# Value products of a head group in one piece instead of four quarters, in a two-layer graph attention kernel

**Profile.** How to read it: one execution, slowest core, us unless ns; L and a number is a source line. 1 busy time by engine, 2 the same in 40 slices (tenths; PEclk the granted TensorE clock), 3 DMA queues, 4 the chain that set the end, 5 groups by cost and what they waited for, 6 DMA issues and landing times.

```text
span 5684.5 us, 120248 instructions
## 1 busy us (share of the span) xinstructions
PE 5278.4 (93%) x43020; PEld 4050.3 (71%) x43020; DVE 3175.1 (56%) x5986; ACT 2960.9 (52%) x5607; POOL 1199.3 (21%) x1343
## 2 busy tenths in 40 slices
PE   3999989999899998999989999899998999989999
PEld 2678766787667776677766777668776687766876
DVE  2554755547455484545845458454583546835467
ACT  2443854438444384444834448344583445834357
POOL 1022410224102241023300233002330023300232
PEclk9999999999899998999989999899998999989999
DMA  8122140231402314023140231402304023140231
GB/s 278 35 103 63 48 102 22 99 77 35 104 20 99 84 34 98 20 99 84 36 100 20 95 84 37 99 20 95 91 31 102 16 95 91 40 93 16 95 97 49
DMA packets 132219, 413.00 MB, mean 73 GB/s; under 512 B 24576, under 2 KB 47744, under 8 KB 128000
## 3 DMA queue, kind: packets, MB, share of 16 engines
q1 hardware_dynamic: 111536, 349.18, 20.4%
q0 software_dynamic: 20048, 55.61, 4.4%
HBM read 236.01 MB, written 30.28 MB: 47 GB/s over the span
## 4 chain that ended last, share of the span: by engine, by line
issue 41%; PE 41%; SPq 5%; DMA 5%; POOL 4%; DVE 3%; ACT 1%; DVEq 0%; POOLq 0%; ACTq 0%
PE ps L996 10%; PE ps L985 7%; PE ps L1029 7%; PE ps L915 5%; PE ps L917 5%; PE ps L916 5%; SPq L346 5%; DMA arena<-stg 3%; POOL O L625 1%; DVE O L381 1%; DMA A<-in_adj 1%; POOL stat L399 1%; POOL maskt L663 1%; DMA arena<-O 1%; PE ps L1003 1%
## 5 line engine op out<-in xcount | busy, mean ns | idle before, releaser
L858 DVE CUSTOM_DVE_ANT_0 T<-ps,A 128x1024 f32<-128x1024 f32 x1184 | 1449.3, 1224 | 1166.5 <-PE ps L987 894.8
L765 ACT ACTIVATE T<-T,nmax 128x1024 f32<-128x1024 f32 x1280 | 1478.4, 1155 | 108.5 <-DVE nmax L858 108.5
L996 PE MATMUL ps<-ident,T 128*128 128x128 f32 x10240 | 1394.2, 280 | 16.4 <-ACT PT L754 9.1
L996 PEld LDWEIGHTS ps<-ident,T 128*128 128x128 f32 x10240 | 1181.7, 143 | 264.3 <-issue 92.4
L754 ACT COPY PT<-ps 128x512 f32<-128x512 f32 x1280 | 750.6, 586 | 1175.9 <-PE ps L996 1171.6
L985 PE MATMUL ps<-arena 96*128 96x512 f32 x2560 | 1116.1, 486 | 144.9 <-DMA arena<-stg 125.6
L1029 PE MATMUL ps<-PT,V 128*48 128x128 f32 (+1 forms) x20480 | 1002.2, 279 | 0.0
L1029 PEld LDWEIGHTS ps<-PT,V 128*48 128x48 f32 (+1 forms) x20480 | 735.6, 115 | 166.7 <-issue 154.5
L985 PEld LDWEIGHTS ps<-arena 96*128 96x128 f32 x2560 | 441.5, 196 | 490.7 <-issue 420.9
L870 DVE COPY PT<-ps 128x512 f32<-128x512 f32 x1024 | 702.7, 686 | 84.2 <-PE ps L996 80.2
L987 PE MATMUL ps<-arena 48*128 48x512 f32 x1024 | 536.4, 524 | 0.0
(11 more groups left out here) (97 smaller groups left out, 6634.9 us busy)
## 6 DMA issues: line engine op xcount, KB each, us to landing
arena<-split_ff SPq DMA_DIRECT2D x96, 768.0 KB, 15.2
A<-in_adj SPq DMA_DIRECT2D x120, 512.0 KB, 3.6
arena<-stg SPq DMA_DIRECT2D x336, 128.0 KB, 5.9
wqk<-split_qk SPq DMA_DIRECT2D x100, 384.0 KB, 5.7
arena<-stg SPq DMA_DIRECT2D x152, 192.0 KB, 6.8
arena<-stg POOLq DMA_DIRECT2D x224, 128.0 KB, 5.4
wv<-split_v SPq DMA_DIRECT2D x17, 1152.0 KB, 8.6
arena<-stg POOLq DMA_DIRECT2D x88, 192.0 KB, 6.0
```

What stands on the lines that cost most here:

```text
L765: nc.scalar.activation(T[:, s % TS, :], T[:, s % TS, :], ACT.Exp, bias=nmax[:, t, h:h + 1], scale=-1.0, accum_out=rsum[:, t, h:h + 1]).the ...
L858: nc.vector.tensor_tensor_reduce(T[:, s % TS, :].rearrange("p (a n) -> p a n", a=2), ps[:, 2 * (s % 2):2 * (s % 2) + 2, :], adj_rows(l, t) ...
L996: mm = pe.transpose(ps[:, 4 + part, k * P:(k + 1) * P], T[:, i % TS, kk * P:(kk + 1) * P], ident[:])
```

**Timings so far.**

| what | value |
|---|---|
| median of 3 runs | 5687.02 us (5683.65 to 5688.78) |
| the profiled execution | 5684.5 us |
| TensorE matmul busy | 5278.4 us (93%) |
| TensorE weight load busy | 4050.3 us (71%) |
| VectorE busy | 3175.1 us (56%) |
| ScalarE busy | 2960.9 us (52%) |
| in 600 to 700 us, second layer's attention: TensorE, VectorE, ScalarE busy | 100.0, 82.7, 88.2 us |
| exponential of a step, ScalarE | 1155 ns each |
| copy of bank 4, ScalarE | 586 ns each |
| copy of bank 5, VectorE | 686 ns each |
| mask and maximum, VectorE | 1224 ns each |

**Reference program.**

```python
# layer 0: 8 heads of 48, bias adj, output projection, feed-forward of 1536, RMS norms, layer norm
# layer 1: 12 heads of 32
q, k, v = (split_heads(x @ W + b) for W, b in ...)
scores = einsum('bhqd,bhkd->bhqk', q, k) / sqrt(32)
scores = scores + beta * adj[:, None]
scores = where(adj[:, None] > 0, scores, -9e15)
probs = softmax(scores, axis=-1)
out = einsum('bhqk,bhkd->bhqd', probs, v)
x = layernorm(x + merge_heads(out))
```

**Patch.** In the second layer the 32 matmuls of a group's value products are issued together in the step whose number is divisible by four, behind that step's transposes. Before, a quarter of them (two key tiles for four heads) stood in each of four steps. The signal that the products are complete comes in the first of the four steps instead of the last. The first layer, whose groups are of two heads, is untouched.

```diff
-PV_PARTS = (1, 4)
+PV_PARTS = (1, 1)
```

**Effect.** Slower: a run takes 1.7% more time than it did.

The kernel went from 5687.9 us to 5786.1 us (medians of 4 runs each). The ratio is 1.0169, with a 95% interval of 1.0154 to 1.0183: slower by 98 us, some 12 us in each of the 8 batches. The granted clock was 0.962 over the span before and 0.961 after, so the clock is no part of it.

What follows compares the result with a forecast made beforehand. TensorE sets the pace before; after, ScalarE's chain between bursts makes a group 8.9 us, 9.1 on average, against about 8.6. Half a microsecond more in 23 groups of 8 batches, about 90 us, gives 5775 us, between 5715 and 5820.

Steps and rivals of the forecast that it cites:

- The chain of terms: Second layer's attention, one group: 0.64 to ScalarE's copy, 2.10 + 1.63 + 1.63, old products' copy, 0.3, 0.2, 1.7 + 0.14, 0.57: 8.9 us.
- one more half: ScalarE's copy of one more half of transposes in every third group: 0.48 us, making 9.1 us on average.
- the number of groups: Second layer: half a microsecond more in each of 23 groups of 8 batches, about 90 us.
- the saving on TensorE: Value products in one piece: three of four changes into and out of narrow products go away, about 0.25 us each.
- a step without products: Second layer's attention: such a step would take TensorE 1.43 us, which ScalarE cannot follow.
- The strongest way to the other side: ScalarE's lag hides behind the burst, TensorE never waits, each group saves 0.75 us: about 5550 us; chance of faster 0.14.

**Why the prediction came out right, and the terms that were off.**

The prediction was 5775 us, between 5715 and 5820, slower; 5786.1 us was measured, slower by 1.7%. Its direction and its mechanism came out, and its sum came close in part by luck, as two of its terms missed to opposite sides.

**The main cause.** With the value products of four heads in one burst, ScalarE idles behind the burst (1.77 us in each group: the next transposes stand behind it in TensorE's order) and then cannot follow the three short steps without products, so that the work it still owes delays the next burst. The last link is a small one: ScalarE's copy of the old products (the sums of the group before) ends its chain, and their transpose on TensorE stands ahead of the burst and waits for it. Merging saves TensorE 0.84 to 0.89 us of its own work a group, and TensorE's waits cost 1.3 us in two groups of three and 1.8 in the third. A group (four steps, from burst to burst) took 8.60 us before and 9.16 on average after, and 0.56 us in some 20 groups of each of 8 batches is 90 of the 98 us measured. By places, in a group of 8.99 us against one of 7.71 us in a kernel with the same TensorE work whose followers (ScalarE and VectorE) have less to do (both copy only 8 of the 128 columns of each tile in PSUM bank 5, which holds the second half of a step's transposes, and ScalarE takes the exponential of half the columns):

| stretch on TensorE | with the change | followers relieved | difference |
|---|---|---|---|
| transposes behind the burst to the next ones | 1.36 | 1.37 | 0 |
| to the third | 2.10 | 1.39 | 0.71 |
| to the fourth | 1.62 | 1.40 | 0.22 |
| to the burst | 1.46 | 1.10 | 0.36 |
| burst to the scores | 1.88 | 1.89 | 0 |
| scores to transposes | 0.57 | 0.56 | 0 |

**That the path runs through ScalarE** was read from its order: a copy, the exponential, the next copy, and the copy of the old products last. Three runs show it. With ScalarE's copy of bank 5 cut from 128 to 8 columns of each tile, the time fell from 5786.1 to 5695.9 us. With VectorE's copy of it cut in the same way, it was 5778.5, within the intervals, and the steady groups kept their 8.99 us. With the small transpose of the old products moved from ahead of the burst to behind it, and its copy on ScalarE behind the step's other copies, the time was 5687.2 us, the loss gone though no work was taken out: the next burst no longer waits for the end of ScalarE's backlog, which it finishes behind the burst instead.

**The chain of terms** in the forecast of a group came to 8.9 us, from ScalarE's first copy over its three steps to the small transpose, the burst and the scores. The trace after has 0.63 us to the first copy, then 5.33 to the copy of the old products (657.88 to 663.21), 0.32 to their transpose, 0.26 to the burst, 1.88 and 0.57, 8.99 us. Every third group, where ScalarE copies one more half, took 9.48 us, or 0.49 more; 0.48 was forecast. The mean of 9.16 was put at 9.1.

**What was mis-sized** is, first, the number of groups. The forecast had half a microsecond in 23 groups of each of 8 batches, some 90 us. The trace has 0.56 us in 20, which is also 90 us: it counted three groups too many and put the loss of each too low. Most of the other 8 of the 98 us lie at the ends of the stage. The stretch ahead of the first small transpose became 0.6 us longer in each batch and the one behind the last full group 0.8 us longer, while the first full group, which in both kernels waits for the mask that GpSimd makes, became 0.8 us shorter on average (12.5 before, 11.7 after); in three batches the group behind it was held up by 0.5 to 1.3 us. Together this is 12.1 us a batch, or 97 us.

Second, the saving on TensorE was put at 0.75 us a group, from three changes into and out of the narrow products at 0.25 us each, and a step without products at 1.43 us. Such a step took 1.36 to 1.40 us. With both followers relieved, a group took 8.55 us in quarters and 7.71 in one piece, so 0.84 us is saved, or 0.28 a change. It did not enter the sum, because ScalarE's chain sets the period whatever TensorE saves. That the narrow products cost time at their edges rather than in their columns is seen in the trace of before as idle gaps of 0.17 us ahead of their weight loads and 0.20 us ahead of the next scores' loads (the waits from 620 to 750 us):

```profile
PEld ps L1029 <- issue: 9.2, 55, 0.2
PEld ps L985 <- issue: 8.9, 45, 0.2
```

The Trainium skill, page "TensorEngine Tiling (Array Packing)", section "Key Properties", says of this: "Changing tiling mode (not just tile) drains the TensorE". By that rule fewer changes of mode are a gain for TensorE, and the traces agree: with both followers relieved, one piece instead of four took 5554.8 instead of 5676.6 us.

**The strongest way to the other side** was that TensorE never waits, at 5550 us. The kernel with both followers relieved is that case, and it took 5554.8 us. That the two figures are so close is partly luck: some 20 us of the gain is what the relief brought with the products in quarters too, and the saving was 0.84 us in 20 groups and not 0.75 in 23. The saving was real, and it needed followers that could take steps of 1.4 us; ScalarE needs 1.61 for an ordinary step and 2.11 for one with both copies. It was not the real kernel's case.

**How close it was.** With the products in two halves the time was 5682.9 us: ScalarE idles 1.02 us behind half a burst instead of 1.77, and the other half stands just ahead of the transposes for which TensorE waited 0.57 us with the whole burst. VectorE stands close behind ScalarE. With ScalarE relieved, TensorE began to wait 0.19 us and more for VectorE's copies, and the time did not fall under that of before.

**What to carry to other kernels.**

Where TensorE hands its results to two other engines through buffers held once, its filler work between the handovers is what lets them catch up. Gathering that work in one place saves the changes in and out of it and takes the slack out of every other step; so compare the shortened step with the followers' step and not only the mean of the group. Here ScalarE had some 7.4 us of work a group (9.16 less 1.77 of idle time). That is less than the 7.7 us which TensorE alone would take for a group, and yet it did not fit: a step of 1.4 us cannot hold 1.6 to 2.1 us of it, and behind the burst ScalarE had only one step's work and then nothing to do. If work is gathered, look at what stands just ahead of it: a small operation there that needs the end of the slowest follower's queue ties the burst to it, and moved behind the burst it cost 0.09 us there, and the group became 0.56 us shorter on average.

**What had not been expected of the hardware.**

The 128x128 transpose of the old products costs nearly nothing behind the burst: 0.09 us between the burst and the next scores, where the same instruction ahead of the burst put 0.26 us between its start and the burst's. And the step without products was shorter than had been worked out from the trace of before (1.36 to 1.40 against 1.43 us).
